# Two layers of attention and feed-forward on one core: the low halves of the gated activations and the residual sums on GpSimd, the final norm shared with ScalarE

## What was changed

The low halves `gu_lo` are made by GpSimd instead of VectorE, in both layers. GpSimd makes the low halves of `hn` two groups ahead, between those of the gated values. The sum with `x0` is made ahead of the down-projection, as `x0 + xb`, in place, over all 128 partitions for the first three groups; VectorE's `residual2` then writes `fin` directly. The last group's sum is written into `fin` by three instructions ahead of its low halves, and its `residual2` is one instruction. The transposes of the third group come after the last `down`. The final norm of the first twelve tiles is made by ScalarE as scale times x plus bias; the last four tiles stay on VectorE. The fourth output transfer is issued ahead of the third.

```diff
--- before.py
+++ after.py
@@ -167,8 +167,9 @@
             "gate_in_psum", "value_in_psum", "gelu_made", "gated", "ffn_y", "ffn_out")]
         s_wsplit, s_wq, s_w12, s_nhi, s_nlo, s_ghi, s_glo = [sem(n) for n in (
             "weight_hi", "wqkv_split", "w12_split", "hn_hi_made", "hn_lo_made", "gated_hi", "gated_lo")]
-        s_fs, s_fs3, s_fcopy = sem("final_sum"), sem("final_sum_of_last_group"), sem("final_copied")
+        s_fs, s_fl, s_fcopy = sem("final_sum"), sem("final_sum_of_last_group"), sem("final_copied")
         s_ft, s_fo, s_out = sem("final_in_psum"), sem("final_normed"), sem("out_written")
+        s_nmr, s_fa = sem("final_bias_made"), sem("final_normed_by_scalar")
 
         def after(eng, semaphore, value):
 
@@ -295,8 +296,11 @@
                     sp.wait_ge(s_tc, TILES * (l + 1))
                     sp.wait_ge(s_ts, 2 * TILES * (l + 1))
                     load_tables()
-            for j in range(GROUPS):
-                sp.wait_ge(s_fo, 4 * (j + 1))
+            for j in (0, 1, 3, 2):
+                if j == 3:
+                    sp.wait_ge(s_fo, 4)
+                else:
+                    sp.wait_ge(s_fa, 4 * (j + 1))
                 sp.dma_start(out.rearrange("b (t p) d -> p (b t) d", p=P)[:, 4 * j:4 * j + 4, :],
                              y_out[:, 4 * j:4 * j + 4, :]).then_inc(s_out, 16)
             sp.wait_ge(s_out, 16 * GROUPS)
@@ -465,19 +469,43 @@
                 if l:
                     split_w12(l)
 
-                for j in range(GROUPS):
+                def hn_low(j):
                     part = slice(GROUP * j, GROUP * (j + 1))
                     pool.wait_ge(s_nhi, GROUPS * l + j + 1)
                     g.tensor_tensor(hn_lo[:, part], hn[:, part], hn_hi[:, part].bitcast(F), ALU.subtract).then_inc(s_nlo, 1)
 
-            pool.wait_ge(s_nlo, GROUPS * DEPTH)
-            for j in range(GROUPS - 1):
-                pool.wait_ge(s_xf, 2 * (GROUPS * (DEPTH - 1) + j + 1))
-                for h, (a, b) in enumerate(HALVES):
-                    after(pool, s_fs, 2 * j + h)
-                    part = slice(GROUP * j + h, GROUP * (j + 1) + h)
-                    g.tensor_tensor(fin[a:b, GROUP * j:GROUP * (j + 1)], xa[a:b, part], x0[a:b, part],
-                                    ALU.add).then_inc(s_fs, 1)
+                def gated_low(J):
+                    after(pool, s_y2, J)
+                    for c, (o, m) in enumerate(CHUNKS):
+                        part = slice(GROUP * c, GROUP * (c + 1))
+                        pool.wait_ge(s_ghi, 3 * J + c + 1)
+                        g.tensor_tensor(gu_lo[0:m, part], gu[0:m, part], gu_hi[0:m, part].bitcast(F), ALU.subtract).then_inc(s_glo, 1)
+
+                def residual_sum(j):
+
+                    if j < GROUPS - 1:
+                        part = slice(GROUP * j + (j > 0), GROUP * (j + 1) + 1)
+                        g.tensor_tensor(x0[:, part], x0[:, part], xb[:, part], ALU.add).then_inc(s_fs, 1)
+                        return
+                    pool.wait_ge(s_hr, GROUPS * DEPTH)
+                    pool.wait_ge(s_fs, GROUPS - 1)
+                    a = GROUP * j
+                    g.tensor_copy(fin[0:64, a:a + 1], x0[0:64, a:a + 1]).then_inc(s_fl, 1)
+                    pool.wait_ge(s_fl, 1)
+                    g.tensor_tensor(fin[0:64, a + 1:N], x0[0:64, a + 1:N], xb[0:64, a + 1:N], ALU.add).then_inc(s_fl, 1)
+                    pool.wait_ge(s_fl, 2)
+                    g.tensor_tensor(fin[64:128, a:N], x0[64:128, a + 1:N + 1], xb[64:128, a + 1:N + 1], ALU.add).then_inc(s_fl, 1)
+                    pool.wait_ge(s_fl, 3)
+                hn_low(0)
+                hn_low(1)
+                for j in range(GROUPS):
+                    if l == DEPTH - 1 and j == GROUPS - 1:
+                        residual_sum(j)
+                    gated_low(GROUPS * l + j)
+                    if l == DEPTH - 1 and j < GROUPS - 1:
+                        residual_sum(j)
+                    if j + 2 < GROUPS:
+                        hn_low(j + 2)
 
 
         @block.tensor
@@ -776,10 +804,7 @@
                 pe.wait_ge(s_w12, 4 * (l + 1))
                 def final_transposes(j):
 
-                    if j == GROUPS - 1:
-                        pe.wait_ge(s_fs3, 2)
-                    else:
-                        pe.wait_ge(s_fs, 2 * (j + 1))
+                    pe.wait_ge(s_xf, 2 * (GROUPS * l + j + 1))
                     after(pe, s_fcopy, j)
                     for t in range(4):
                         ins = tr(ps[:, 7, P * t:P * (t + 1)], fin[:, GROUP * j + P * t:GROUP * j + P * (t + 1)], ident[:])
@@ -788,11 +813,9 @@
                 for j in range(GROUPS + 1):
                     if j < GROUPS:
                         up(j, GROUPS * l + j)
-                    if l == DEPTH - 1 and j == GROUPS:
-                        final_transposes(2)
                     if j:
                         down(j - 1, GROUPS * l + j - 1)
-                    if l == DEPTH - 1 and 2 <= j < GROUPS:
+                    if l == DEPTH - 1 and j >= 2:
                         final_transposes(j - 2)
                 if l == DEPTH - 1:
                     final_transposes(3)
@@ -967,11 +990,20 @@
                     if l == DEPTH - 1 and j >= 2:
                         final_copy(j - 2)
                 if l == DEPTH - 1:
+                    act.wait_ge(s_ve, 3)
+                    act_fn(std[:, 0:8], std[:, 0:8], ACT.Sqrt).then_inc(s_sd, 1)
                     final_copy(2)
-                    act.wait_ge(s_ve, 3)
-                    act_fn(std[:, 0:12], std[:, 0:12], ACT.Sqrt).then_inc(s_sd, 1)
+
+            def final_norm(t):
+                act_fn(y_out[:, t, :], y_out[:, t, :], ACT.Identity, bias=std[:, t:t + 1], scale=rstd[:, t:t + 1]).then_inc(s_fa, 1)
+            act.wait_ge(s_nmr, 1)
+            for t in range(8):
+                final_norm(t)
             act.wait_ge(s_ve, 4)
-            act_fn(std[:, 12:16], std[:, 12:16], ACT.Sqrt).then_inc(s_sd, 1)
+            act_fn(std[:, 8:16], std[:, 8:16], ACT.Sqrt).then_inc(s_sd, 1)
+            act.wait_ge(s_nmr, 2)
+            for t in range(8, 12):
+                final_norm(t)
 
 
         @block.vector
@@ -1198,48 +1230,42 @@
                     v.scalar_tensor_tensor(gu[0:m, part], ps[0:m, 2 * c + 1, :], b1[0:m, l, 0, c:c + 1],
                                            ge[0:m, part], ALU.add, ALU.mult).then_inc(s_gu, 1)
 
-                def gated_low(J):
-                    after(dve, s_y2, J)
-                    for c, (o, m) in enumerate(CHUNKS):
-                        part = slice(GROUP * c, GROUP * (c + 1))
-                        dve.wait_ge(s_ghi, 3 * J + c + 1)
-                        v.tensor_tensor(gu_lo[0:m, part], gu[0:m, part], gu_hi[0:m, part].bitcast(F), ALU.subtract).then_inc(s_glo, 1)
-
                 def residual2(j, J):
                     dve.wait_ge(s_y2, J + 1)
+                    if l == DEPTH - 1 and j == GROUPS - 1:
+                        part = slice(GROUP * j, GROUP * (j + 1))
+                        dve.wait_ge(s_fl, 3)
+                        v.scalar_tensor_tensor(fin[:, part], ps[:, 6, :], cols[:, l, 2:3], fin[:, part],
+                                               ALU.add, ALU.add).then_inc(s_xf, 2)
+                        return
+                    if l == DEPTH - 1:
+                        dve.wait_ge(s_fs, j + 1)
                     for h, (a, b) in enumerate(HALVES):
                         part = slice(GROUP * j + h, GROUP * (j + 1) + h)
-                        v.scalar_tensor_tensor(xa[a:b, part], ps[a:b, 6, :], cols[a:b, l, 2:3], xb[a:b, part],
-                                               ALU.add, ALU.add).then_inc(s_xf, 1)
+                        whole = slice(GROUP * j, GROUP * (j + 1))
+                        v.scalar_tensor_tensor(fin[a:b, whole] if l == DEPTH - 1 else xa[a:b, part], ps[a:b, 6, :], cols[a:b, l, 2:3],
+                                               (x0 if l == DEPTH - 1 else xb)[a:b, part], ALU.add, ALU.add).then_inc(s_xf, 1)
                 for j in range(GROUPS):
                     J = GROUPS * l + j
-                    gate(J, 0)
-                    gate(J, 1)
-                    if j < GROUPS - 1:
-                        gate(J, 2)
+                    for c in range(len(CHUNKS)):
+                        gate(J, c)
                     if j:
                         residual2(j - 1, J - 1)
-                    if j == GROUPS - 1:
-                        gate(J, 2)
-                    gated_low(J)
                     if l == DEPTH - 1 and j >= 2:
                         final_stats(j - 2)
                 if l == DEPTH - 1:
-                    final_stats(2)
-                    inverse_std(2, slice(0, 12))
+                    var_eps(2, slice(0, 8))
                 residual2(GROUPS - 1, GROUPS * (l + 1) - 1)
 
-            dve.wait_ge(s_xf, 2 * GROUPS * DEPTH)
-            for h, (a, b) in enumerate(HALVES):
```

(16 more changed lines are left out.)

## What the kernel has to compute

```python
def _layer(x, wqkv, qs, ksc, wo, lg, lb, w1, b1, w2, b2):   # DIM 128, 8 heads of 64, window 64, HID 341
    h = shift_token(x)                       # the second half of the features moves down by one token
    q, k, v = heads(h @ wqkv)
    q, k = rotary_xpos(l2norm(q) * qs, l2norm(k) * ksc)
    x = x + local_attention(q, k, v) @ wo
    h = shift_token(x)
    h = (h - mean(h)) / sqrt(var(h) + 1e-05) * lg + lb
    a, g = split(h @ w1 + b1)
    x = x + (a * gelu(g)) @ w2 + b2
    return x

x = layernorm(x + attention(x, Wq, Wk, Wv))
y = x
for l in range(2):
    y = _layer(y, ...)
out = layernorm(x + y)
```

## Where the time went without the edit

| What | us |
| --- | --- |
| measured, median of 3 runs | 573.31 (571.54 to 576.32) |
| profiled execution | 571.92, its span 570.0 |
| busy in the span: PE, DVE, ACT, POOL | 482.2, 355.1, 347.7, 297.7 |

### One profiled run, no edit

The page is one execution under the profiler, slowest core; times in us unless marked ns, Lnnn a source line. Parts: engine busy times, 40 slices in busy tenths (PEclk is TensorE's granted clock), DMA queues, the critical chain, the costliest instruction groups (busy, mean ns, idle before and its releaser), DMA issues.

```text
span 570.0 us, 12109 instructions
## 1 busy us (share of the span) xinstructions
PE 482.2 (85%) x4405; PEld 383.6 (67%) x4405; DVE 355.1 (62%) x688; ACT 347.7 (61%) x999; POOL 297.7 (52%) x287
## 2 busy tenths in 40 slices
PE   6598999998696889999994969976899999977842
PEld 4367788886575678888863747755788888745531
DVE  1554645548598656666534696995666656418797
ACT  2315433344596767777768546984777777786430
POOL 6731100002499887787562122998978786323340
PEclk9879999998798899999998998998999999997966
DMA  9400000004623322222382001322122223200002
GB/s 296 123 1 2 0 1 1 1 1 76 165 113 114 99 77 75 76 78 75 90 174 35 1 1 55 116 107 84 39 76 75 90 80 95 76 1 1 0 2 74
DMA packets 42183, 37.69 MB, mean 66 GB/s; under 512 B 21987, under 2 KB 28429, under 8 KB 42125
## 3 DMA queue, kind: packets, MB, share of 16 engines
q1 hardware_dynamic: 42124, 36.92, 22.6%
HBM read 27.47 MB, written 9.44 MB: 65 GB/s over the span
## 4 chain that ended last, share of the span: by engine, by line
PE 46%; POOL 19%; issue 11%; DVE 11%; ACT 5%; SPq 5%; DMA 1%; POOLq 0%; DVEq 0%; ACTq 0%
POOL qk_all L420 5%; PE ps L531 4%; POOL big L427 4%; PE ps L698 4%; PE ps L677 4%; PE ps L689 4%; PE ps L639 3%; PE ps L557 3%; PE ps L666 3%; PE ps L640 3%; PE ps L755 2%; PE ps L546 2%; DVE nmax L1001 2%; POOL scaled L402 2%; PE ps L757 2%
## 5 line engine op out<-in xcount | busy, mean ns | idle before, releaser
L882 ACT ACTIVATE big<-ps,smax 128x128 f32<-128x128 f32 x256 | 90.4, 370 | 30.1 <-DVE smax L1147 30.0
L453 POOL TENSOR_TENSOR big<-big,sinv 128x1024 f32<-128x1024 f32 x32 | 60.7, 1897 | 54.7 <-DVE sinv L1153 54.7
L427 POOL TENSOR_TENSOR big<-qk_all,scaled 128x1024 f32<-128x1024 f32 x32 | 86.1, 2691 | 0.5
L639 PE MATMUL ps<-ident,big 128*128 128x128 f32 x256 | 66.0, 296 | 8.0 <-POOL big L427 8.0
L882 ACT ACTIVATION_READ_ACCUMULATOR big<-ps,smax 128x1 f32 x256 | 53.7, 210 | 0.0
L1147 DVE TENSOR_REDUCE smax<-ps 128x4 f32<-128x512 f32 x64 | 41.2, 685 | 15.4 <-PE ps L666 14.5
L639 PEld LDWEIGHTS ps<-ident,big 128*128 128x128 f32 x256 | 37.6, 147 | 16.3 <-issue 10.0
L620 PE MATMUL ps<-wqkv_hi,hs_hi 128*128 128x512 f32 x96 | 40.6, 422 | 8.2 <-ACT v_tmp L856 4.3
L888 ACT ACTIVATE big<-ps 128x512 f32<-128x512 f32 x64 | 38.8, 606 | 13.7 <-PE ps L677 13.6
L557 PE MATMUL ps<-qk_all,big 128*128 128x128 f32 x272 | 39.6, 288 | 3.5 <-DVE big L233 2.1
L677 PE MATMUL ps<-ident,big 128*128 128x128 f32 x256 | 39.4, 276 | 3.5 <-ACT big L888 1.9
(11 more groups left out here) (163 smaller groups left out, 1355.4 us busy)
## 6 DMA issues: line engine op xcount, KB each, us to landing
v_dram<-v_tmp SPq DMA_DIRECT2D x32, 256.0 KB, 2.0
vs<-v_dram SPq DMA_DIRECT2D x32, 256.0 KB, 2.8
vm<-v_dram SPq DMA_DIRECT2D x62, 128.0 KB, 3.1
scaled<-in_xpos SPq DMA_DIRECT2D x8, 512.0 KB, 7.1
qk_all<-in_rope SPq DMA_DIRECT2D x4, 512.0 KB, 7.5
wqkv<-in_w_qkv SPq DMA_DIRECT2D x2, 768.0 KB, 7.3
scaled<-in_x SPq DMA_DIRECT2D x4, 256.0 KB, 4.3
out<-qk_all SPq DMA_DIRECT2D x4, 256.0 KB, 2.3
```

Source lines behind the costliest of these rows:

```text
L427: g.tensor_tensor(tc[u].rearrange("p (s h) d -> p s h d", s=2), qk_all[:, t].rearrange("p (s h) d -> p s h d", s=2), scaled[:, 0, :, t:t + ...
L453: g.tensor_tensor(pr.rearrange("p (b k) -> p b k", b=8), sc[u].rearrange("p (b k) -> p b k", b=8), sinv[:, :, None].to_broadcast([P, 8, P] ...
L639: mm(ps[:, bank, P * g:P * (g + 1)], cos[:, c:c + P], ident[:], is_transpose=True, start=True, stop=False)
L882: act_fn(sc[u][:, P * c:P * (c + 1)], ps[:, score_bank(u, b), P * g:P * (g + 1)], ACT.Exp, bias=smax[:, u, c:c + 1], accum_out=ssum[:, c:c ...
```

## Measured

The edit saved 2.5% of the run time.

The changed kernel takes 558.0 us (median of four runs, 556.72 to 560.95) against 574.13 us before (four runs here, 571.54 to 576.32). The ratio is 0.9749, with a 95% interval of 0.9706 to 0.9792, which is 11.9 to 16.9 us less. The forecast was 563 us with a range of 558 to 569 us; the measured time lies exactly on the lower edge of that range.

What follows compares the result with a forecast made beforehand. VectorE was taken to pace the second layer's feed-forward before the change, GpSimd after it. 573.3 - 6 (second layer) - 2.5 (first layer) - 2 (tail) = about 563 us, range 558 to 569 us.

Steps and rivals of the forecast that it cites:

- VectorE set the pace of the second layer's stage: Second layer's feed-forward: VectorE busy 25.84 of 28 us between 530 and 558 us, TensorE only 18.22.
- 6 us in the second layer, from low halves that leave VectorE: Second layer: taking `gu_lo` off VectorE cuts groups from 9 us, ending the last down-projection about 6 us earlier.
- GpSimd as pace-setter at 7 us a group: Second layer: three low halves, one of `hn` and one sum on GpSimd, 1.4 us each, 7 us a group.
- The last group's sum adds 3 us, half of it hidden: Last group, second layer: sum ahead of its low halves adds about 3 us, half hidden under the projection wait.
- The first layer gains 2.5 us: First layer's feed-forward: 4.2 us on GpSimd replace 1.9 on VectorE, whose queue stops delaying gates and residual; 2.5 us gained.
- The tail gains 2 us: Tail: one pass of about 0.75 us replaces 1.53 + 1.40, norms move to ScalarE, third group's work is postponed; net 2 us.
- The sum: 10.5 us forecast in parts: Whole kernel: gains of 6, 2.5 and 2 us taken from 573.3 us give about 563 us.
- The way to the other side, GpSimd passes of 1.7 us throughout: Both layers: 8.6 us a group, TensorE waits for GpSimd, about 577 us; slower by over 1% given 0.04.

Runs made afterwards that it cites:

- the first part alone: Changed kernel with the low halves of the gated values back on VectorE, sums still made ahead: 564.82 us, ratio 0.9852 to the kernel before.
- the second alone: Kernel before with the low halves of the gated values on GpSimd, old sums, transposes and norm kept: 565.83 us, ratio 0.988 to the kernel before.

## Afterwards

### Why the prediction was right, and which steps of it were not

The forecast was 563 us, 11 us less than before; measured were 558.0 us, 16.1 us less by the medians, 14.4 by the ratio of 0.9749. The direction, the stages and the order of size were right, and the time lies on the very edge of the range of 558 to 569 us: a fraction of a microsecond less would have been outside. The second layer's gain was under-estimated and put down to half of its cause, and GpSimd was taken for a slower pace-setter than it is.

The main cause of the gain, for the 7.4 to 8.7 us of it that lie in the second layer, is that GpSimd's two-input passes no longer run beside VectorE's two-input passes over the same kind of data. In the kernel before, the second layer's three subtractions for the low halves took VectorE 5.0, 4.1 and 4.0 us a group while GpSimd added the residuals beside them, and 1.9 us in the same code with GpSimd idle. With the sums made early and the subtractions left on VectorE, two of these three groups took 1.9 us again, and the third 3.9 us. Six such adds put into the first layer, and nothing else, lengthened that stage from 37.3 to 43.5 us and the kernel by 1.21%. That is most of the 8.0 us by which the second layer's stage was the longer one. Of these 6.2 us, 4.1 are longer waits of TensorE for the low halves, and 2.1 are the same matmuls at a lower granted clock (0.82 against 0.87).

- **VectorE set the pace of the second layer's stage: right.** It was busy for 37.9 of 45.4 us there; after, for 22.5 of 38.0 us, and TensorE waits 0.5 us between the groups and 2.5 us before the last projection. The 5.8 us that TensorE waited before the last projection for a sum on GpSimd were no limit of their own: with the third group's transposes moved behind that projection, and nothing else changed, the wait for VectorE's low halves grew from 4.0 to 8.7 us and the stage became only 1.0 us shorter.
- **6 us in the second layer, from low halves that leave VectorE: too small, and the reason only half of it.** The two traces differ by 7.4 us, but that of the changed kernel ran the start of the stage at a granted clock of 0.60, against 0.80 before; another execution of the same stage, at 0.81 there, was 8.7 us shorter than before. With the low halves put back on VectorE, and the sums made early, the first three in whole passes of 128 partitions, the stage was still 5.5 us shorter than before, and the kernel took 564.82 us, 1.5% less. Some of this, up to 1.0 us, is the third group's transposes and statistics, which come later in that kernel. With the low halves on GpSimd and the old sums the stage gained 4.0 us (565.83 us for the kernel, 1.2% less). So the parts nearly add up, 9.5 against 8.7 us.

  Each takes most of the interference away and leaves a wait that the other removes: TensorE waited 3.8 us before the last projection for VectorE's low halves with the first part alone, and 3.8 us for GpSimd's sum with the second alone. How much of the 4.0 us is the interference and how much the plain work taken off VectorE, no run separates. The prediction named GpSimd's sums beside the slow subtractions, but did not draw from it that moving the sums alone would be worth as much as moving the low halves. The pair that it compared, 5.0 and 1.9 us, was also the widest: the other groups took 4.1 and 4.0 us in the second layer, and one in the first took 3.17 us beside GpSimd's low halves of `hn` and its splitting of the layer's first outputs.
- **GpSimd as pace-setter at 7 us a group: wrong by a tenth, and enough to miss who sets the pace.** The term was one pass at 1.4 us; in the middle of the stage it measured 1.27 to 1.31 us, so that five passes make 6.3 us (a group's low halves started at 529.64 and the next group's at 535.91). TensorE's own 27 matmuls at 0.23 us a step are 6.2 us. The two engines are level, and TensorE stayed full up to the last group but for one wait of 0.5 us.
- **The last group's sum adds 3 us, half of it hidden: the half was mis-sized.** Its three instructions ran from 541.12 to 544.03 us, and the first high half was ready at 543.25, so about 0.8 us of them was exposed (the low halves started at 544.10).
- **The first layer gains 2.5 us: right, 2.8 us.** There VectorE's subtractions took 1.9 to 3.2 us a group against 3.7 to 3.9 on GpSimd, but VectorE's queue of subtractions, gates and residuals no longer delays the last group: its first low half started 29.2 us into the stage (339.20) instead of 32.7 us (341.08), and TensorE waited 2.3 us for low halves in the stage instead of 4.3 us. With the low halves on VectorE the stage is back at 37.3 us. In other executions of the same code the stage took 35.3 us, so the term is 2.0 to 2.8 us.
- **The tail gains 2 us: right, 2.0 us.** `residual2` and the sum went from 1.53 + 1.40 us to one pass of 0.75 us; the norm on ScalarE and the new order of the output transfers are worth 0.9 us together (9.8 us for the tail, 10.7 us with the norm on VectorE and the transfers in their old order). The transposes, copy and statistics of the third group, which now stand behind the last projection, take a part back; put there in the kernel before, they lengthened its tail by 1.9 us. These figures make 1.2 us and not 2.0, so they do not carry over from one kernel to the other in full, and where the rest lies stays open.
- **The sum: 10.5 us forecast in parts, 12.2 us found in them.** Between 12.2 us and the 14.4 us of the ratio lie 2.2 us. The clock accounts for 1.3 us of them: the profiled execution of the changed kernel had a granted clock of 0.936 against 0.947 to 0.952 in its other three runs, and its second stage took 1.3 us more than the same instructions in another kernel's run. The rest is not located; the profiled execution was the slowest of the four, and the first stage of single executions began anywhere between 307 and 312 us.
- **The way to the other side, GpSimd passes of 1.7 us throughout: did not come.** GpSimd's passes were that long (1.6 to 1.8 us) beside VectorE's subtractions and, at the start of the stage, beside its passes over `hn`, and the change took the subtractions away. VectorE's gates, residuals and statistics that run beside GpSimd now, with one input in PSUM or a single one in SBUF, left both engines' times alone: the gate took 0.75 us before and after. Only the small pass over 8 columns ahead of the square root took 0.63 us beside GpSimd, where one alone took 0.17 us.

The Trainium skill states in SBUF — State Buffer, section "SBUF: two separate sides", that VectorE and GpSimd share one pair of SBUF ports as an exclusive lock: a VectorE instruction in one of its two-port modes takes it, and one with two SBUF inputs takes it against a GpSimd instruction that reads SBUF; the later one waits for the whole instruction of the other. The runs agree in who disturbs whom: three subtractions of two SBUF inputs took 1.89 us alone and 3.9 to 5.0 us beside GpSimd's adds, and the gate, with one operand in PSUM, 0.75 us either way. A VectorE pass over one SBUF input, the scale and shift of `hn`, was slower beside GpSimd too, 1.38 us (at 517.01 us in the kernel before, with GpSimd busy on the low halves of `hn` from 514.88 to 518.11) against 0.55 us (at 513.58). In size the trace is milder than the rule: an add of 1.28 us and a subtraction of 0.68 us that wait for each other in turn would take 1.96 us each, an estimate, and side by side they took 1.6 to 1.8 us.

The Trainium skill gives in GPSIMD Engine Reference, section "Engine selection", that two-input elementwise work is about twice as slow on GpSimd; here a pass of 128x512 took 1.28 us there and 0.68 us on VectorE, so the trace agrees.

### What to carry to other kernels

Before moving work off a busy VectorE, compare one of its instructions with itself in a stretch where GpSimd is idle. If it takes two or three times as long beside GpSimd, the first remedy is to keep the two engines' two-input passes apart in time, by making a sum early or in fewer passes (worth up to 5.5 us here); giving the work to GpSimd altogether is the second (4.0 us here). Before adding or subtracting such gains from single traces, compare the granted clock of the stages: here a stage of the same instructions differed by 1.3 us between two executions, so two gains that nearly add up (9.5 against 8.7 us) looked as if they overlapped by 2.1 us. A large entry in the table of waits is worth what the next wait behind it leaves: here 5.8 us of waiting were worth 1.0 us.

### What the runs showed of the hardware

- A GpSimd pass over 64 partitions and 512 elements took as long (1.28 us) as one over 128 partitions (1.31 us); over 85 partitions it was no shorter either (the low halves took 1.26 to 1.31 us in every chunk). Splitting the sum in two halves by partitions had doubled it, to 2.6 us undisturbed.
- The interference goes both ways: VectorE's subtraction went from 0.68 up to 1.8 us, GpSimd's add from 1.28 to between 1.6 and 1.8 us.
- The slower engine in sequence can be the faster choice: three low halves took 3.8 us on GpSimd and 1.9 us on a VectorE that GpSimd left alone, and the first layer's stage still became 2.0 to 2.8 us shorter.
- After a wait of 6.6 us TensorE's matmuls of 512 columns started 0.43 us apart, later 0.23 us apart, in the kernel before, in the changed one and in the one with the norm on VectorE; these are the levels of 1.2 and 2.4 GHz. How long the slow stretch lasted differed between executions of the same instructions: in the changed kernel's the granted clock was 0.60 over the first 7.7 us of the second stage's projections and the steps of 0.43 us went on for 6.1 us; in the kernel before it was 0.80 and they went on for 3.1 us, and in the one with the norm on VectorE 0.81 and 2.7 us.
